# A graph layer with linear attention and a routed feed-forward net: the convolutions' work placed inside the last 48 steps of each layer

**Trace summary.** The page is one execution under the profiler, slowest core; times in us unless marked ns, Lnnn a source line. Parts: engine busy times, 40 slices in busy tenths (PEclk is TensorE's granted clock), DMA queues, the critical chain, the costliest instruction groups (busy, mean ns, idle before and its releaser), DMA issues. The chain is left out here.

```text
span 3317.0 us, 45225 instructions
## 1 busy us (share of the span) xinstructions
PE 2369.2 (71%) x10847; PEld 1754.6 (53%) x10847; DVE 1747.8 (53%) x4268; ACT 619.3 (19%) x1318; POOL 1965.4 (59%) x2107
## 2 busy tenths in 40 slices
PE   3366766666776678356666566666669499999998
PEld 2244444444444446234444344434448399999997
DVE  6144444444444456245444455555556666676666
ACT  2000000000000005000000011110006444444443
POOL 1566666666666653766666666666644155555554
PEclk9777888888877879677777877787789599999999
DMA  6333333333333322444444445444431455555551
GB/s 170 114 94 88 93 90 90 92 91 92 89 93 88 89 77 80 122 138 139 141 147 140 140 146 148 146 145 144 144 92 63 170 185 148 148 148 151 148 149 20
DMA packets 177902, 397.25 MB, mean 120 GB/s; under 512 B 42393, under 2 KB 96570, under 8 KB 169514
## 3 DMA queue, kind: packets, MB, share of 16 engines
q0 software_dynamic: 96800, 233.29, 26.7%
q1 hardware_dynamic: 50926, 103.38, 8.7%
q10 hardware_dynamic: 30012, 58.67, 5.2%
HBM read 322.87 MB, written 75.01 MB: 120 GB/s over the span
## 5 line engine op out<-in xcount | busy, mean ns | idle before, releaser
L644 POOL DMA_INDIRECT rows<-rows_layer,srcs x1564 | 1538.3, 984 | 762.3 <-issue 382.0
L705 PE MATMUL l_bank<-rows,sel 128*128 x3332 | 1191.5, 487 | 638.8 <-issue 246.1
L695 DVE TENSOR_TENSOR acc<-acc,l_bank 128x256 f32 x1666 | 698.9, 419 | 1233.1 <-remote 546.7
L705 PEld LDWEIGHTS l_bank<-rows,sel 128*128 128x128 f32 x3332 | 700.3, 235 | 1013.3 <-issue 482.7
L1638 PE MATMUL ps_y<-whl,hhi 128*128 128x512 f32 x896 | 320.8, 398 | 0.0
L1594 POOL DMA_INDIRECT out<-ys,g_sum x112 | 179.9, 1606 | 200.5 <-DVE ys L1550 175.2
L673 DVE TENSOR_TENSOR sel<-iota_n,dloc 128x512 f32<-128x512 f32 x418 | 286.4, 686 | 20.1 <-issue 20.1
L1509 ACT ACTIVATE hr<-ffn_bank,vec 128x256 f32<-128x256 f32 x448 | 212.7, 475 | 374.2 <-PE ffn_bank L1450 336.8
L1448 PE MATMUL ffn_bank<-xh,whl 128*128 128x256 f32 x896 | 252.2, 281 | 2.4 <-DVE xl L1524 2.4
L1449 PE MATMUL ffn_bank<-xl,whl 128*128 128x256 f32 x896 | 252.0, 281 | 0.0
L1450 PE MATMUL ffn_bank<-xh,whl 128*128 128x256 f32 x896 | 251.9, 281 | 0.0
(11 more groups left out here) (273 smaller groups left out, 2208.3 us busy)
## 6 DMA issues: line engine op xcount, KB each, us to landing
whl<-w_hi SPq DMA_DIRECT2D x32, 1024.0 KB
whl<-w_lo SPq DMA_DIRECT2D x32, 1024.0 KB
rows<-rows_layer,srcs POOLq DMA_INDIRECT x1564
w_qkv<-wide ACTq DMA_DIRECT2D x49, 335.0 KB
w_hi<-whi ACTq DMA_DIRECT2D x49, 335.0 KB
w_lo<-wlo ACTq DMA_DIRECT2D x49, 335.0 KB
rows_layer<-acc SPq DMA_DIRECT2D x25, 256.0 KB, 2.1
rows_x<-acc SPq DMA_DIRECT2D x7, 910.0 KB
```

Source lines behind the costliest of these rows:

```text
L644: pool.indirect_dma_start(rows[:, (n + 1) % ROWS, :], None, table[layer], bass.IndirectOffsetOnAxis(ap=srcs[:, n:n + 1], axis=0)).then_inc ...
L695: v.tensor_tensor(to, to, step_bank(s), ALU.add).wait_op(sem(f"summed{layer}"), s + 1, "sem-ge").then_inc(sem(f"added{layer}"), 1)
L705: t.matmul(step_bank(s), sel[:, s % SELS, :], rows_flat[:, bass.ds(slot * D, D)], start=True, stop=True).wait_op(sem(f"here{layer}"), t.to ...
```

**Old kernel.**

| | us |
|---|---|
| median of 3 runs (lowest, highest) | 3337.45 (3336.45, 3337.88) |
| profiled execution, span from its first to its last instruction | 3317.0 |
| median less span | 20.45 |
| preparation, up to the first gather | 93.9 |
| layer 0 up to its step 785 | 1117.2 |
| layer 0, steps 785 to 832 | 46.2 |
| end of layer 0 to layer 1's first gather (stage c0) | 68.9 |
| layer 1 up to its step 785 | 1118.4 |
| layer 1, steps 785 to 832 | 42.8 |
| convolution, statistics and logits in stage route | 97.4 |
| rest of stage route | 63.0 |
| stage ffn | 669.2 |

**Task.**

```python
xn = layernorm(x)
# graph branch, two layers; loops added, norm = dis[src] * dis[dst], dis = rsqrt(in-degree with the loop)
h = elu(segment_sum((xn @ W1)[src] * norm, dst) + b1)
h = elu(segment_sum((h  @ W2)[src] * norm, dst) + b2)
# linear attention, 8 heads of 32: q = elu(xn Wq) + 1, k = elu(xn Wk) + 1
mix = (q @ (k^T v)) / max(q . sum(k), 1e-6) @ Wproj + bproj
x = x + h + mix
# routed feed-forward net: top 2 of 8 experts
y = layernorm(x); n = layernorm(y)
probs = softmax(y @ Wr + br); (e1, e2), (p1, p2) = top_k(probs, 2)
expert(e) = gelu((n * ln_g[e] + ln_b[e]) @ W1[e] + b1[e]) @ W2[e] + b2[e]
x = x + (p1 * expert(e1) + p2 * expert(e2)) / (p1 + p2)
```

**Patch.** The stage `c0` and the convolution part of `route` are gone. Their work is written into the layers' last 48 steps (`TAIL_AT` = 785 to 832), one block a step, by functions `tail(k)`, k = step - 785; k runs on behind the last step until the last block is through. At step 785 + k:

- **TensorE**, ahead of the step's own product: the product with W for block k - 2, the transposes of block k (after `added >= ET + k`); in layer 1 also the router's product for block k - 8 and the transposes of `node`'s block k - 7.
- **ScalarE**: copy of block k's transposes, in layer 1 the copy of block k - 7's, exponential of block k - 2; in layer 0 the scaling of block k - 3 by dis (in place of GpSimd).
- **VectorE**, behind the step's addition: bias for block k - 2, elu of block k - 3; in layer 1 its addition onto `node` (in place of GpSimd) and the statistics.
- **SP**: behind its count of tiles, the stores to `table[1]` (25, two blocks each), in layer 1 those to the output (8).

The scaling by dis moves behind the product, into the operation that adds the bias. Elu takes one operation less: the bias is raised by 1 beforehand, and min(exp(z - 1), 1) max z is elu + 1; the 1 is taken off in the scaling of layer 0 and by bproj - 1 in layer 1. The context work runs at step 782 and k = 1. The four banks of the tail's work in layer 0 are those that the attention used; in layer 1 the tail's steps alternate between two banks instead of four (`narrow`), the other two serve the tail, and a bank `logits` stays open into `route`. GpSimd's constants still stand at the start of `route`.

```diff
+TAIL_AT = ET + PSB - 1
+CLOSE_AT = NT * TURN - 2
+        def narrow(layer, s):
+            return layer == 1 and s >= TAIL_AT
...
-                t.wait_ge(sem(f"added{layer}"), s - PSB + 1)
+                t.wait_ge(sem(f"added{layer}"), s - (2 if narrow(layer, s) else PSB) + 1)
...
+        def whole_sum(eng, layer, c):
+            eng.wait_ge(sem(f"added{layer}"), ET + c)
+        def tail_tensor(t, layer, k, to_t, to_z, aggt):
+            if 0 <= k - 2 < NT:
+                c = k - 2
+                t.wait_ge(sem(f"c_at{layer}"), c + 1)
+                if c >= 2:
+                    t.wait_ge(sem(f"c_z{layer}"), c - 1)
+                for j in range(KC):
+                    ins = t.matmul(to_z[c % 2][:, 0:D], aggt[:, c % 3, j * P:(j + 1) * P], w_g[layer][:, j, :],
+                                   start=(j == 0), stop=(j == KC - 1))
+                ins.then_inc(sem(f"c_m{layer}"), 1)
+            if 0 <= k < NT:
+                whole_sum(t, layer, k)
+                if k >= 2:
+                    t.wait_ge(sem(f"c_at{layer}"), k - 1)
+                for j in range(KC):
+                    ins = t.transpose(to_t[k % 2][:, j * P:(j + 1) * P], accv[:, k, j * P:(j + 1) * P], ident[:, :])
+                ins.then_inc(sem(f"c_t{layer}"), 1)
+        def tail_copy(a, layer, k, to_t, aggt):
+            if k < NT:
+                a.wait_ge(sem(f"c_t{layer}"), k + 1)
...
+                a.activation(aggt[:, k % 3, :], to_t[k % 2][:, 0:D], ACT.Copy).then_inc(sem(f"c_at{layer}"), 1)
+        def tail_exp(a, layer, c, zz, ez):
...
+                a.activation(ez[:, c % 2, :], zz[:, c % 2, :], ACT.Exp, bias=minus[:, 0:1]).then_inc(sem(f"c_e{layer}"), 1)
+        def tail_z(v, layer, c, to_z, zz):
...
+                v.scalar_tensor_tensor(zz[:, c % 2, :], to_z[c % 2][:, 0:D], dis[:, c:c + 1], b_g[layer][:, :],
+                                       ALU.mult, ALU.add).then_inc(sem(f"c_z{layer}"), 1)
+        def tail_elu(v, layer, c, to, zz, ez):
...
+                v.scalar_tensor_tensor(to, ez[:, c % 2, :], 1.0, zz[:, c % 2, :], ALU.min, ALU.max
...
@@ layer 0, ScalarE @@
+                    for k in range(NT + 3):
+                        tail_copy(a, 0, k, to_t, aggt)
...
+                        tail_exp(a, 0, k - 2, zz, ez)
+                        if 0 <= k - 3 < NT:
+                            c = k - 3
+                            a.wait_ge(sem("c_h0"), c + 1)
+                            a.activation(accv[:, c, :], accv[:, c, :], ACT.Identity, scale=dis[:, c:c + 1],
+                                         bias=ndis[:, c:c + 1]).then_inc(sem("c_u0"), 1)
@@ layer 1, VectorE @@
+                    def tail(k):
+                        tail_z(v, 1, k - 2, to_z, zz)
+                        if 0 <= k - 3 < NT:
+                            c = k - 3
+                            tail_elu(v, 1, c, hh[:, c % 2, :], zz, ez)
+                            v.wait_ge(sem("c_h1"), c + 1)
+                            v.wait_ge(sem("a_node"), NT)
+                            v.tensor_tensor(node[:, c, :], node[:, c, :], hh[:, c % 2, :], ALU.add).then_inc(sem("c_u1"), 1)
+                            v.wait_ge(sem("c_u1"), c + 1)
+                            v.bn_stats(stat_f[:, c, :], node[:, c, :]).then_inc(sem("f_s"), 1)
@@ layer 1, TensorE, behind tail_tensor @@
+                        if 0 <= k - 8 < NT:
+                            c = k - 8
+                            t.wait_ge(sem("f_at"), c + 1)
+                            for j in range(KC):
+                                ins = t.matmul(ps_l[:, c * NX:(c + 1) * NX], xst[:, c % 2, j * P:(j + 1) * P], w_r[:, j, :],
+                                               start=(j == 0), stop=(j == KC - 1))
+                            ins.then_inc(sem("f_l"), 1)
+                        if 0 <= k - 7 < NT:
+                            c = k - 7
+                            t.wait_ge(sem("c_u1"), c + 1)
+                            if c >= 1:
+                                t.wait_ge(sem("f_at"), c)
+                            for j in range(KC):
+                                ins = t.transpose(ps_xt[:, j * P:(j + 1) * P], node[:, c, j * P:(j + 1) * P], ident[:, :])
+                            ins.then_inc(sem("f_t"), 1)
```

More of the change, by code:

```diff
@@ L720, in vector_steps, with tensor_steps @@
                     between(s // TURN, s % TURN)
-        def tensor_steps(t, layer, between):
+                if tail and s >= CLOSE_AT:
+                    tail(s - TAIL_AT)
+        def tensor_steps(t, layer, between, tail=None):
             tiles = tiles_of(0)
             for s in range(STEPS):
+                if tail and s >= CLOSE_AT:
+                    tail(s - TAIL_AT)
                 step_sum(t, layer, s, tiles[s])
@@ L754, in _ @@
                     tiles_here(sp, 0)
+                    for c in range(0, NT, 2):
+                        n = min(2, NT - c)
+                        sp.wait_ge(sem("c_u0"), c + n)
+                        sp.dma_start(table[1][c * P:(c + n) * P, :].rearrange("(h p) d -> p h d", p=P),
+                                     accv[:, c:c + n, :]).then_inc(sem("tab1"), 16)
+                    sp.wait_ge(sem("tab1"), PAIRS * 16)
                 @block.gpsimd
@@ L841, in between @@
                             ins.then_inc(sem("m_kv"), 1)
[L842 to L854, removed]
@@ L981, in gps_layer @@
+                    tensor_steps(t, 0, between, tail)
+                    for k in range(IN_TAIL, NT + 2):
+                        tail(k)
+        logit_ctx = ExitStack()
+        ps_l = logit_ctx.enter_context(nc.psum_tensor("logits", [P, 512], F32))
         with ExitStack() as ph:
@@ L1114, in between, with tail @@
                             ins.then_inc(sem("a_o"), 1)
-                    tensor_steps(t, 1, between)
+                    def tail(k):
+                        tail_tensor(t, 1, k, to_t, to_z, aggt)
+                        if k == 6:
+                            t.wait_ge(sem("a_mix"), NT)
+                            for c in range(KC):
+                                ins = t.matmul(ps_l[:, NT * NX:(NT + 1) * NX], ones[:, :], w_r[:, c, :],
+                                               start=(c == 0), stop=(c == KC - 1))
+                            ins.then_inc(sem("f_ws"), 1)
+                        if 0 <= k - 8 < NT:
[5 more added lines that the diff above has]
+                            ins.then_inc(sem("f_l"), 1)
+                        if 0 <= k - 7 < NT:
+                            c = k - 7
+                            t.wait_ge(sem("c_u1"), c + 1)
[4 more added lines that the diff above has]
+                            ins.then_inc(sem("f_t"), 1)
+                    tensor_steps(t, 1, between, tail)
+                    for k in range(IN_TAIL, NT + 8):
+                        tail(k)
         steps_ctx.close()
@@ L1121, in gps_layer @@
             ctx_name[0] = "route"
-            work = sb(ph, "work1", [P, 12, 2 * D])
-            sc, aggt, zz, ez, hh = conv_views(work)
-            xst = [work[:, 10 + q, :] for q in range(2)]
             lo_hot = [sb(ph, f"lo_hot{q}", [P, P, 2 * XCH], BF16) for q in range(2)]
```

287 lines of the change are left out of this document (104 added, 183 removed).

**Forecast.** Merged steps bound by TensorE in layer 0 (1.75 us), by TensorE and VectorE about equally in layer 1 (2.5 us). Gains 25.15 and 8.05 us, total 33.2, off 3337.45 gave 3304 us; range 3284 to 3340 us.

**Outcome.** The edit saved 1.0% of the run time.

The changed kernel takes 3302.15 us (median; 3299.18 to 3308.6 in 4 runs) where the kernel before took 3336.95 (3331.98 to 3337.88 in 4 runs): a ratio of 0.9897, 95% interval 0.9885 to 0.9909, 34.8 us less. The forecast was 3304 us, 33.2 us less. The sum came out right; the steps show that several of its terms did not, and that they cancelled.

What follows compares the result with a forecast made beforehand.

Steps and rivals of the forecast that it cites:

- The work sums: TensorE's transposes and products in one merged step: 1.52 us in layer 0, 2.14 us in layer 1 with the router.
- the division by 0.95: TensorE's work per merged step divided by an expected granted clock of 0.95, as in the old convolution stages (0.91 and 0.96).
- 0.13 us for register loads: Added to TensorE's merged step for register loads every fourth step, taken from a range of 0 to 0.25 us.
- Layer 1's owner: Merged step of layer 1: TensorE 2.38 us, VectorE 2.31; the longer in each step gives 2.51, taken as 2.5 us.
- a busier VectorE as a sign: Layer 1's tail: a VectorE busier than TensorE would make VectorE's pattern the bound.
- no gather is on the path: At the tail's start 12 gathers are left; a slower step only delays the release of their buffers.
- The context block: Moved to step 782: 1.7 us on either engine, taken as nothing, with 2 us either way in the range.
- The drain of layer 1: Behind layer 1's last addition: some nine more TensorE rounds, the last ones 1.2 us each, about 10.5 us in all.
- The new wait: Routing stage: VectorE waits 1.1 us at the end of its chain for GpSimd's preparations, formerly hidden by the convolution.
- Lockstep: Rival, chance 0.18: handovers between four engines add up, merged steps take 2.0 and 2.8 us, 3330 us in total.
- The clock: Rival, chance 0.14: short waits keep TensorE at 1.2 GHz part of the time; clock 0.75 in both tails gives 3346 us.
- Better than thought: Loads hide wholly and VectorE's pattern is smoothed: steps 1.55 and 2.3 us, 3285 us; counted within the forecast's own case.

Runs made afterwards that it cites:

- the residual experiment: Changed kernel, but GpSimd adds the residual for 36 of layer 1's 49 blocks and VectorE takes all statistics two steps later: ratio 0.9861 to the kernel before.

**Why the prediction was right, point by point.**

**The work sums were exact, the surcharges not.** TensorE's work, 1.52 and 2.14 us, was measured as 1.51 (timeline) and 2.13 (with the residual moved). What I added was wrong: the division by 0.95 (the granted clock is 1.00) and 0.13 us for register loads, which TensorE's queued work hides: of the last 46 rounds from transposes to transposes in layer 0, 45 take 1.51 to 1.53 us, though its queue loads registers in every fourth step. Layer 0: 73.7 us for 47 x 1.75 = 82.3. Layer 1: 107.8 for 117.5.

**Layer 1's owner.** The prediction took the longer of the two engines in each single step, 2.51 us. Even with TensorE's measured 2.13 this rule gives (2.13 + 2.13 + 2.57 + 2.71)/4 = 2.39, and 2.30 were measured: where VectorE's step is short, TensorE falls behind, and in the long steps it catches up, so VectorE's pattern alone, 9.26/4 = 2.31, sets the step. The prediction named a busier VectorE as a sign; the busy shares (0.89 against 0.96) don't show it, only the missing gaps between its operations and the residual experiment do.

**What was costed too low.** From the 782nd to the 786th addition are 8.9 and 7.3 us against 3.2 and 3.7 before. In layer 1 this is not the change's: five of the nine profiles with the new layer 1 have 3.7 to 3.9. In layer 0 all nine profiles with the new layer have 6.3 us or more, the three with the old one 3.2, 3.2 and 5.9. One addition there has this in front of it in the changed kernel's waits (idle in all, times, longest; "remote" is a release that the profile cannot name):

```profile
DVE acc L704 <- remote: 5.2, 1, 5.2
```

Gathers are still being issued then, so it may be a wait for rows, which is not shown. The prediction's "no gather is on the path" was not safe in the trace of before either: the five steps from the 786th to the 791st addition took 11.0 us there and 4.1 in its second profile, and in the first TensorE waits once for the count of landed tiles (L660). Even the quickest of the nine profiles has 3 us more there than the quickest of before. The context block, 1.7 us of work that I took at nothing, lies there too; its share was not separated.

The drain of layer 1 takes 14.3 us instead of 10.5: the rounds are 1.35 us and, when the clock falls at its end, 2.0, as this part of the changed kernel's timeline shows, and below it the two parts of the drain with the granted clock, 1.00 and then 0.50 (columns as in the earlier trace rows):

```profile
2551.00 0.42 PE L1161 MATMUL l_bank<-ident,node 128*128 128x128 f32 x2
...
2552.36 0.42 PE L1161 MATMUL l_bank<-ident,node 128*128 128x128 f32 x2
...
2554.12 0.67 PE L1161 MATMUL l_bank<-ident,node 128*128 128x128 f32 x2
2554.82 0.38 ACT L1054 ACTIVATE xst<-l_bank 128x256 f32<-128x256 f32 x1 [1.63 <-PE l_bank L1161]
2555.26 1.02 PE L1152 MATMUL logits<-w_r,xst 128*128 128x8 f32 x4 [0.47 <-ACT xst L1054]
2556.13 0.67 PE L1161 MATMUL l_bank<-ident,node 128*128 128x128 f32 x2
```

```profile
2544.00:2552.90 8.90, 7.19 (x50) 5.90 (x48) 7.82 (x21) 4.20 (x11) 0.00 (x0) 1.00 0.03 10
2553.00:2559.60 6.60, 4.10 (x16) 3.21 (x16) 0.00 (x0) 0.96 (x3) 0.00 (x0) 0.50 0.38 121
```

The clock fell 9.0 us behind the last addition here, and 6.5 us behind it in the kernel with two banks in both layers, whose unedited drain took 15.7 us instead of 14.3. So this term varies by more than 1 us between executions; the prediction had no falling clock in it.

**The new wait.** I had VectorE wait 1.1 us for GpSimd's finished constants, at the end of its chain. It came in the middle, 4.3 us long, because GpSimd's work held VectorE itself. At the end nothing was left to wait for: from the logits' use to the top two are 4.65 us after and 4.56 before. I had looked at the hand-over, and not at which operations run beside each other.

**The sum.** From the 782nd addition of layer 0 to the first of layer 1: forecast 3.15 + 82.25 + 4.5 + 8.6 = 98.5 us (the first and last as before the change: four steps, and the way from the last scaled block to layer 1's first addition), measured 8.9 + 73.7 + 13.2 = 95.8. Layer 1 up to the logits' use: forecast 3.7 + 117.5 + 10.5 + 1.35 + 1.72 = 134.8, measured 137.0, of which the steps took 9.7 less, the start 3.6, the drain 3.8 and VectorE's chain 4.5 more. Over both layers the steps took some 18 us less than forecast, and the starts, the drain and the chain some 17 more. That the total came within 2 us of 3304 is these errors cancelling, and with the start of layer 1 varying by itself it is luck in part.

**The rivals.** Lockstep is out: in layer 0 two banks make no difference and the step is 1.51 us without a gap on TensorE; in layer 1, where the number of banks was not varied, the step is 2.30 us and not 2.8. The clock is out: the full clock was granted in the last 42 steps of both layers. The Trainium skill's "A second HAM failure mode: psum-queue depth-cycling" ("TensorE: Matmul & The Clock Gate") is not borne out here: with two step banks the granted clock is 1.00 in the last 42 steps of layer 1 here, and of layer 0 in the experiment. "Better than thought" had the right steps (1.55, 2.3), but its 3285 us leaves out what was costed too low.

**What to carry to other kernels.**

Where serial stages with different owners are merged, sum the work of each engine for a merged step at the full clock and look which engine has no gaps; surcharges for loads belong to the engine whose queue they block, here VectorE, and not to one with work queued. On the engine that sets the step, put other work between an operation and the one that reads its result: 0.13 us a step here. Before small work on GpSimd loses its cover, look which VectorE operations will run beside it, not only who waits for its result. Compare stage by stage between the same events, since a stretch that waits for gathered rows can vary by more than the change gains.

**What the runs showed of the hardware.**

The kernel before took 3321 us (median) on two chips and 3349 on a third, and 3337 in the first measurement, whose chip is not on record. Its two profiles differ by 28.9 us, and the stretches that wait for rows by 33.2 (1109.9 against 1128.6 us, 1109.2 against 1123.7), while the last stretch stays at 731 to 733 in all twelve profiles of this case. A register load on VectorE's queue took 0.95 us in the median and up to 2.7:

```profile
L688 DVEq TENSOR_LOAD <-words x418: 292/947/2719, 93.9 to 2537.6; - x140
```
